# The three projections of the first attention layer as Strassen products

### What is the reference?

```python
def proj(x, W, bias):
    y = x @ W.T + bias
    y = y.reshape(b, s, H, dk, M)
    return jnp.transpose(y, (0, 2, 1, 3, 4))
qh = proj(q, Wq, bq)
kh = proj(k, Wk, bk)
vh = proj(v, Wv, bv)

def interfere(x):
    return x + 0.1 * amp[0] * jnp.einsum('bhsdi,hij->bhsdj', x, interference)
qh, kh, vh = (interfere(qh), interfere(kh), interfere(vh))
```

### What does the change do?

The two stages become one, `project`. For each of keys, queries and values the work is cut into four phases of 512 tokens, and in each phase the 1024 x 1024 weight and the 1024 x 512 operand are cut in 2 x 2 blocks. The eight block products become the seven of Strassen's method in Winograd's form: seven products of 512 outputs x 512 inputs x 256 tokens, each still in three passes. For keys and queries a matmul has 256 columns (tokens), for values 512 (outputs). The normalised and turned x goes to DRAM (`xn0`) and comes back in blocks. Operand sums (T1 to T4) are made on VectorE, but for T1 of the first phase; weight sums S1 and, for the second and third weight, S4 stay on GpSimd. Products that belong to one sum accumulate in one pair of PSUM banks; where a partial sum is used twice, ScalarE (for values VectorE) copies a bank pair to another. Low parts of results are made on VectorE. Folds of the next weight and the turns of x are placed between products. In the first attention stage the places of some buffers and the waits for the last value stores follow; in `ffn0_project1` a wait of ScalarE on the store of x1 moves ahead of three operations.

```diff
+QUADS = ("C11", "C22", "C12", "C21")
...
+    PHASES, WEIGHTS = 12, 3
+    RING, HI_RING, COLS = 10, 3, 2 * P
...
+    keyed = lambda n: n < 8
+    weight = lambda n: n // 4
...
+    TURNS = (5, 7, 8, 10, 11, 13, 14, 15, 32, 33, 34, 35, 37, 38, 39, 41)
...
+        zb, wb, xb, fb = banks[:, 0:2, :], banks[:, 2:4, :], banks[:, 4:6, :], banks[:, 6:8, :]
+        bank_of = {0: zb, 1: zb, 2: wb, 3: zb, 4: xb, 5: wb, 6: xb}
...
+            def combine(n, which):
+                o = {k: source(7 * n + k) for k in range(7)}
+                if which == "T3":
+                    dve.wait_ge(block_in[3], 16 * (n + 1))
+                    dve.wait_ge(block_in[5], 16 * (n + 1))
+                    if n:
+                        dve.wait_ge(mm, product_done(7 * n + 4 - RING))
+                    dve.tensor_tensor(o[4][:], o[5][:], o[3][:], ALU.subtract).then_inc(combined["T3"], 1)
+                if which == "T2":
+                    dve.wait_ge(combined["T3"], n + 1)
+                    dve.wait_ge(block_in[0], 16 * (n + 1))
+                    dve.tensor_tensor(o[2][:], o[4][:], o[0][:], ALU.add).then_inc(combined["T2"], 1)
+                if which == "T1":
+                    dve.wait_ge(combined["T3"], n + 1)
+                    dve.wait_ge(block_in[0], 16 * (n + 1))
+                    dve.tensor_tensor(o[3][:], o[3][:], o[0][:], ALU.subtract).then_inc(combined["T1"], 1)
+                if which == "T4":
+                    dve.wait_ge(combined["T2"], n + 1)
+                    dve.wait_ge(block_in[1], 16 * (n + 1))
+                    if n:
+                        dve.wait_ge(mm, product_done(7 * n + 6 - RING))
+                    dve.tensor_tensor(o[6][:], o[1][:], o[2][:], ALU.subtract).then_inc(combined["T4"], 1)
...
+            def operand_lo(m):
...
+                dve.tensor_tensor(low(m)[:], source(m)[:], chi[m % HI_RING][:].bitcast(F32), ALU.subtract).then_inc(lo_done, 1)
...
+                dve.tensor_tensor(weight_half(wlo[i], h), weight_half(split_source(w, i), h),
+                                  weight_half(whi[i], h).bitcast(F32), ALU.subtract).then_inc(w_lo, 1)
...
+            def result_lo(n, quad):
+                hi, lo = buffers(n, quad)
+                dve.wait_ge({"C22": c22_hi, "C12": c12_hi}[quad], n + 1)
+                dve.tensor_tensor(keys[lo][:].bitcast(F32R), keys[lo][:], keys[hi][:],
+                                  ALU.subtract).then_inc({"C22": c22_lo, "C12": c12_lo}[quad], 1)
+
+            def take(n, i, h):
+                if i == 1 and keyed(n):
+                    dve.wait_ge(c11_hi, 2 * n + h + 1)
+                    if h == 0:
+                        until_free(dve, n, "C11", 1)
+                    hi, lo = buffers(n, "C11")
+                    for q in (2 * h, 2 * h + 1):
+                        a = dve.scalar_tensor_tensor(block_of(lo, q).bitcast(F32R), bank_block(zb, q), first_bias(n, q),
+                                                     block_of(hi, q), ALU.add, ALU.subtract)
+                    a.then_inc(c11_lo, 1)
+                elif i == 6 and keyed(n):
+                    dve.wait_ge(c21_hi, 2 * n + h + 1)
+                    if h == 0:
+                        until_free(dve, n, "C21", 1)
+                    hi, lo = buffers(n, "C21")
+                    dve.tensor_tensor(half_of(n, lo, h).bitcast(F32R), bank_half(n, xb, h), half_of(n, hi, h),
+                                      ALU.subtract).then_inc(c21_lo, 1)
+                elif i in (4, 5):
+                    quad, pair, count = (("C22", xb, c22), ("C12", wb, c12))[i - 4]
+                    dve.wait_ge(mm, product_done(7 * n + i, h))
+                    dve.wait_ge(p5_out, 2 * n + h + 1)
+                    if h == 0 and i == 4:
+                        until_free(dve, n, quad, len(buffers(n, quad)) - 1)
+                    dve.tensor_tensor(half_of(n, buffers(n, quad)[-1], h), bank_half(n, pair, h),
+                                      half_of(n, buffers(n, "C12")[-1], h), ALU.add).then_inc(count, 1)
...
+            LOWS = {0: (), 1: (2,), 2: (3, 4), 3: (5,)}
+            for n in range(PHASES):
+                w, v = n // 4, n % 4
+                for i in range(7):
+                    T = 7 * n + i
+                    if T:
+                        take(*divmod(T - 1, 7), 1)
+                    if T == 0:
+                        for which in ("T3", "T2", "T4"):
+                            combine(0, which)
+                        third_weight(0, 0)
+                        second_weight(0, 0)
+                        fourth_weight(0)
+                    if T == 1:
+                        weight_lo(0, 2, 0)
+                        third_weight(0, 1)
+                        second_weight(0, 1)
+                        fourth_weight(1)
+                    if i == 4 and n + 1 < PHASES:
+                        combine(n + 1, "T3")
+                        combine(n + 1, "T2")
+                    if i == 5 and n + 1 < PHASES:
+                        combine(n + 1, "T1")
+                        combine(n + 1, "T4")
+                    for m in LOWS.get(T, (T + 2,)):
+                        if m < 7 * PHASES:
+                            operand_lo(m)
+                    if T == 1:
+                        weight_lo(0, 2, 1)
+                    if 2 <= T < 6:
+                        for h in range(2):
+                            weight_lo(0, T + 1, h)
+                    if i == 0 and 0 < n <= 8:
+                        result_lo(n - 1, "C12")
+                    if i == 6 and keyed(n):
+                        result_lo(n, "C22")
+                    if v == 3 and w < 2:
+                        if i == 3:
+                            third_weight(w + 1, 0)
+                        if i == 4:
+                            third_weight(w + 1, 1)
+                        if i == 5:
+                            for h in range(2):
+                                second_weight(w + 1, h)
+                                weight_lo(w + 1, 0, h)
+                        if i == 6:
+                            for h in range(2):
+                                weight_lo(w + 1, 4, h)
+                    if v == 0 and w and i < 5:
+                        for h in range(2):
+                            weight_lo(w, (1, 2, 3, 5, 6)[i], h)
+                    for t, tick in enumerate(TURNS):
+                        if T == tick:
+                            normalise(t)
+                        if T == tick - 1:
+                            moments(t)
+                    if n == PHASES - 1 and 2 <= i < 6:
+                        output_weights_lo(2 * i - 4)
+                        output_weights_lo(2 * i - 3)
+                    take(n, i, 0)
...
+            def take(n, i, h):
+                qs = (2 * h, 2 * h + 1)
+                if i == 0 and keyed(n):
+                    act.wait_ge(mm, product_done(7 * n, h))
+                    if n:
+                        act.wait_ge(c12, 2 * n - 1 + h)
+                    for q in qs:
+                        a = act.activation(bank_block(wb, q), bank_block(zb, q), ACT.Identity, bias=first_bias(n, q))
+                    a.then_inc(copied_a, 1)
+                if i == 1 and keyed(n):
+                    act.wait_ge(mm, product_done(7 * n + 1, h))
+                    if h == 0:
+                        until_free(act, n, "C11", 0)
+                    hi = buffers(n, "C11")[0]
+                    for q in qs:
+                        a = act.activation(block_of(hi, q).bitcast(F32R), bank_block(zb, q), ACT.Identity, bias=first_bias(n, q))
+                    a.then_inc(c11_hi, 1)
+                if i == 2 and keyed(n):
+                    act.wait_ge(mm, product_done(7 * n + 2, h))
+                    if n == 0:
+                        act.wait_ge(differences, 1)
+                    else:
+                        act.wait_ge(c21_lo, 2 * n - 1 + h)
+                    for q in qs:
+                        a = act.activation(bank_block(xb, q), bank_block(wb, q), ACT.Identity, bias=deltas[weight(n)][:, q:q + 1])
+                    a.then_inc(copied_b, 1)
+                if i == 3:
+                    act.wait_ge(mm, product_done(7 * n + 3, h))
+                    buf = buffers(n, "C12")[-1]
+                    if h == 0:
+                        until_free(act, n, "C12", len(buffers(n, "C12")) - 1)
+                    act.activation(half_of(n, buf, h), bank_half(n, zb, h), ACT.Copy).then_inc(p5_out, 1)
+                if i == 6:
+                    act.wait_ge(mm, product_done(7 * n + 6, h))
+                    if h == 0:
+                        until_free(act, n, "C21", 0)
+                    buf = buffers(n, "C21")[0]
+                    if keyed(n):
+                        act.activation(half_of(n, buf, h).bitcast(F32R), bank_half(n, xb, h), ACT.Copy).then_inc(c21_hi, 1)
+                    else:
```

(233 more changed lines are left out.)

912 lines of the change are left out of this document (439 added, 473 removed).

### Where does the old version spend its time?

How to read it: one execution, slowest core, us unless ns; L and a number is a source line. 1 busy time by engine, 2 the same in 40 slices (tenths; PEclk the granted TensorE clock), 3 DMA queues, 4 the chain that set the end, 5 groups by cost and what they waited for, 6 DMA issues and landing times. The chain is left out here.

```text
span 1992.5 us, 46921 instructions
## 1 busy us (share of the span) xinstructions
PE 1912.3 (96%) x18846; PEld 1514.7 (76%) x18846; DVE 1053.3 (53%) x1813; ACT 706.5 (35%) x1145; POOL 443.8 (22%) x373
## 2 busy tenths in 40 slices
PE   8999999999998999999999899999799999999998
PEld 8988888888876777777776478888467777777787
DVE  6542322121125555555554566564678888884546
ACT  3221320111013444344344223333456676674211
POOL 0000000000002111111110333334456666651000
PEclk9999999999997999999999999999799999999999
DMA  6423544435277445445452445554754444532444
GB/s 227 147 107 127 169 148 156 148 104 198 86 278 283 165 192 220 170 193 217 166 199 76 165 169 190 189 189 162 219 168 138 145 144 147 152 112 105 144 144 141
DMA packets 171678, 328.74 MB, mean 165 GB/s; under 512 B 58320, under 2 KB 92752, under 8 KB 163344
## 3 DMA queue, kind: packets, MB, share of 16 engines
q1 hardware_dynamic: 169440, 326.05, 46.3%
q10 hardware_dynamic: 2096, 0.61, 0.1%
HBM read 200.25 MB, written 125.83 MB: 164 GB/s over the span
## 5 line engine op out<-in xcount | busy, mean ns | idle before, releaser
L1486 ACT ACTIVATE a_pt<-a_st_bank 128x1024 f32<-128x1024 f32 x128 | 131.2, 1025 | 267.3 <-PE a_st_bank L1535 267.3
L1831 POOL TENSOR_TENSOR a_sm<-a_sm,a_nmax 113x1024 f32<-113x1024 f32 x84 | 159.7, 1908 | 86.0 <-DVE a_nmax L1882 86.0
L1428 DVE TENSOR_REDUCE a_nmax<-a_s_bank 128x8 f32<-128x1024 f32 x122 | 149.2, 1223 | 12.8 <-PE a_s_bank L1523 6.3
L1398 POOL TENSOR_TENSOR wo_xin<-wo_xin,wo_gbias 128x1024 f32<-128x1024 f32 x16 | 38.1, 2382 | 362.1 <-DMA wo_xin<-in_x 362.1
L1876 DVE TENSOR_TENSOR a_sm<-a_s_bank,a_band 113x1024 f32<-113x1024 f32 x84 | 102.6, 1222 | 23.6 <-PE a_s_bank L2127 20.6
L227 PE MATMUL q_qb<-q_xt_hi,wq_hi 128*128 128x512 f32 (+1 forms) x320 | 111.6, 349 | 0.8 <-DVE wq_lo L169 0.8
L227 PE MATMUL q_qb<-q_xt_hi,wq_lo 128*128 128x512 f32 (+1 forms) x320 | 111.0, 347 | 0.0
L227 PE MATMUL q_qb<-q_xt_lo,wq_hi 128*128 128x512 f32 (+1 forms) x320 | 110.9, 347 | 0.0
L2127 PE MATMUL a_s_bank<-a_ks,a_qs 64*49 64x256 f32 x1344 | 96.2, 402 | 14.8 <-DVE a_sm L1876 8.8
L1228 PE MATMUL f_banks<-f_hi,f_xt_hi 128*128 128x512 f32 x256 | 105.7, 413 | 3.7 <-DVE f_x L1124 2.3
L1882 DVE TENSOR_REDUCE a_nmax<-a_sm 113x16 f32<-113x1024 f32 x84 | 102.5, 1220 | 2.9
(11 more groups left out here) (248 smaller groups left out, 4449.0 us busy)
## 6 DMA issues: line engine op xcount, KB each, us to landing
k<-raw SPq DMA_DIRECT2D x64, 256.0 KB, 2.5
a_qs<-q SPq DMA_DIRECT2D x16, 1024.0 KB, 5.5
a_ks<-k SPq DMA_DIRECT2D x16, 1024.0 KB, 7.4
a_vraw<-v SPq DMA_DIRECT2D x32, 304.0 KB
q_xin<-in_x SPq DMA_DIRECT2D x16, 512.0 KB, 4.5
q<-q_out_lo SPq DMA_DIRECT2D x32, 256.0 KB, 2.6
q<-q_out_hi SPq DMA_DIRECT2D x32, 256.0 KB, 2.7
kv_cin<-in_ctxT SPq DMA_DIRECT2D x16, 512.0 KB, 5.0
```

What stands on the lines that cost most here:

```text
L1398: pool.tensor_tensor(xin[:, k, :], xin[:, k, :], gbias[:], ALU.add).then_inc(based, 1)
L1428: dve.tensor_reduce(to, scores[:].rearrange("p b (h x) -> p b h x", h=4), X, ALU.max, negate=True).then_inc(maxed, 1)
L1486: act.activation(pt[:, s % 2], st_bank[:].rearrange("p b (h x) -> p (b h) x", h=4), ACT.Exp).then_inc(expd, 1)
L1831: pool.tensor_tensor(sm[live, k], sm[live, k], nmax[live, k, :].unsqueeze(2).to_broadcast([LIVE, 16, KEYS]), ALU.add).then_inc(shifted, 1)
```

### What were the times without the change?

| what | before |
|---|---|
| median of 3 runs | 1994.83 us (1990.39 to 1995.27) |
| the profiled execution, its own time | 1994.3 us |
| its span | 1992.5 us |
| TensorE (PE) busy in the span | 1912.3 us, 96% |
| VectorE (DVE) busy | 1053.3 us, 53% |
| ScalarE (ACT) busy | 706.5 us, 35% |
| GpSimd (POOL) busy | 443.8 us, 22% |
| mean granted TensorE clock, share of full | 0.986 |

### Faster or slower?

Change in run time: +2.0%.

The kernel became slower: 2031.55 us (median of 4 runs, 2026.97 to 2035.58) against 1992.61 us for the kernel before (4 runs). The ratio is 1.0196, with a 95% interval of 1.0166 to 1.0225.

What follows compares the result with a forecast made beforehand. TensorE's stream of projection matmuls was taken to set the time until about 600 us. It shrinks 50 us, new waits lose 32 and 6 us of old waits go: 24 us less, 1971 us, range 1954 to 1991.

Steps and rivals of the forecast that it cites:

- The stream of matmuls: TensorE's projection matmuls: 0.12 us per narrow, 0.227 us per wide; the stream falls from 525 to 475 us, 50 us less.
- The start: Projection start: operand sums, weight-sum halves and high and low parts before the third product add about 13 us idle.
- The two changes of weight: Projection stage, two places where one tick holds about 10 us of VectorE work: 5 us lost at each.
- The ticks with layer norm, 5 us: Projection ticks with layer norm, where VectorE's work does not fit beside a product: 5 us lost.
- The way to a slower kernel: Chain of sum, high part, low part, bank copy 1 us late in 84 products: about 2030 us; slower had chance 0.08.
- The wait on x1 that moved ahead: At a later stage border, the wait on x1 that moves forward may cost 2 us.
- the gain of 24 us: Whole kernel: 50 us shorter stream, less 32 us of new waits, plus 6 us of today's waits that go.
- the prediction's terms for the stage: Projection stage waits: start 13 us, weight changes 10, layer norm 5, hand-overs between phases 2, against some 6 us going.

### Why was the prediction wrong?

**Main cause.** The change packs the stores of k into phases half as long as before. The new stage stores the same 8 MB of keys for each 512 tokens while TensorE needs only 40 us for such a phase, where before it did a value group in between (about 87 us for the two, 384 wide matmuls of 0.227 us). Every load of the next operand stands in the same in-order queue of SyncE behind these stores, 40 in a phase, and the DMA engines, 43% busy with the queue while the kernel before stored its keys, are 73% busy from 85 to 230 us. So operand blocks, x tiles and a weight row came late, VectorE and then TensorE stood still, and TensorE's idle time in the stage went from 15.6 to 83.8 us. With half as many stores and half the key bytes, all products and sums of the change kept, the kernel took 1981.79 us, against 2031.55 with the change as it is and 1990.87 for the kernel before beside it.

**The stream of matmuls: right.** The prediction took 0.12 us for a narrow and 0.227 us for a wide matmul and got 50 us less to do. The changed kernel shows 0.119 and 0.227 us at full clock.

**The clock: a term that was missing.** Stretches at the granted clock of 0.50, 1.2 GHz, each of which begins in a stall, hold 42.9 us of TensorE's busy time in the stage; there narrow matmuls start 0.21 us apart in place of 0.12. That is about 21 us lost (an estimate, half of the 42.9), and it fits the busy time, which fell by 27.2 us and not by 50. The prediction had no term for it. With it the stage adds up: 50 us less to do, 68.2 us more idle, 21 us at the low clock, so about 40 us longer; measured were 41.0.

**The start: right in kind, three times too large.** The prediction gave the chain of sums and low parts ahead of the third product 13 us more idle time. In the first 70 us, up to the first turn of x, TensorE was idle 14.0 us after and 9.9 us before, 4.2 more. A wait of 4.6 us lies just ahead of the third product, where the prediction put it.

**The two changes of weight: right, a bit small.** The prediction gave 5 us each to the ticks in which VectorE prepares the next weight. They were 5.5 and 7.5 us, and they stayed in every run that relieved the transfers (5.5 and 7.4).

**The ticks with layer norm, 5 us: the step that failed.** The prediction gave 5 us to the products between which x is normalised and turned. TensorE waited 34.2 us for VectorE before these turns, stood a further 4.3 us before the first of them, and the wait for a row of Wq added 13.7 us. The prediction counted the work of VectorE and ScalarE and left the transfers, and their place in the queue, out of the sum altogether. VectorE was not overloaded in the longest stall: it stood idle 16.76 us until an operand block landed, which had been asked for behind ten stores. The part that comes from compute was about right: with half the key bytes and the stores of x left out, 5.6 us of waits were left at the turns (3.2 before the first, where VectorE was busy without a pause, and 2.4). With one more VectorE instruction of 1.2 us ahead of each of the 84 low parts, 102 us in all, the kernel got only 24.4 us longer.

**The way to a slower kernel.** The prediction named it as a chain of sum, high part, low part and copy that runs late by 1 us in each of 84 products, for 2030 us. The time came out so by chance, the mechanism did not: the loss lies in a few long stalls (up to 16.7 us) behind late loads and in the low clock after them, and most of it goes when transfers are taken away. A run with less work for VectorE was not made.

**Queue or bytes.** Both act, and the runs divide them only in part. Issuing the block and x loads and the x stores from ScalarE brought 26 us (2005.81), half as many stores brought 19 us (2012.45), and the two together no more (2013.06), with the DMA engines full for 30 us and more at a time (share 1.01 to 1.04, 330 to 353 GB/s). In this last kernel the blocks of ctx stood behind no store and still took a median of 14.7 us from issue to landing, against 6.2 us in the changed kernel: there the transport took long. ScalarE also lost time to issuing them, so this run does not show that the queue had stopped to matter. Then writing each key part once in place of twice brought a further 31 us (2012.45 to 1981.79), and leaving out the stores of x 6 us more (1975.45). The step with half the bytes also has 12 stores in a phase in place of 20, and its 32 stores of 240 KB were issued faster (median 0.82 us against 1.19), so its 31 us come from the bytes and from what they do to the queue. How much each gives is open: a run with the bytes halved and all 40 stores kept was not made.

**The later stages.** The wait on x1 that moved ahead was given 2 us. The part behind the projections was 8.3 us shorter (1376.7 against 1385.0 us), but with the key bytes halved it was 1385.9 us, so nothing is carried by it. Why it varies was not looked into.

**What is left without the transfers.** With half the key bytes and no stores of x the stage ended 20 us earlier than in the kernel before (587.2 against 607.5 us), close to the gain of 24 us that the prediction had worked out from the compute engines alone. It comes about by other terms: 50 us less to do, 16.5 us more idle (32.1 against 15.6, where the prediction's terms for the stage make 24), and about 12 us lost at the low clock, half of the 23.4 us that TensorE was busy there (an estimate). That kernel took 1975.45 us.

### What carries over to other kernels?

When a stage is made shorter on its busiest engine, divide its bytes and its transfers to issue by the new length, phase by phase; the mean DMA share of the old stage, 0.46, hid what the new key phases would need. Loads that start the next step should not stand behind a burst of stores in one in-order queue, and a part that is written twice for the reader's convenience can be read twice in its place. A wait that ends on VectorE is not VectorE's fault until its own idle time has been looked at.

### What did the runs show of the hardware?

- Issuing got slower when the DMA engines were fuller. The same 32 stores of 240 KB took a median of 1.19 us to issue with all key bytes and 0.82 us with half of them, where the DMA share from 85 to 230 us was 0.82 and 0.61. A load of x from ScalarE's queue took 3.57 us to issue at 109 us, with the engines full.
- Loads from a second queue landed late while the engines were full. With loads on ScalarE's queue and stores on SyncE's, a block of ctx of 512 KB took a median of 14.7 us to land, against 6.2 us where SyncE issued both.
- The row of an issue can hold a wait. One of 4.41 us for a block load on ScalarE's queue was a wait for TensorE for 4.3 us, where the median row is 0.38 us.
- Relieving the issue queue in two ways did not add up (2005.81 and 2012.45 alone, 2013.06 together). The DMA share was 1.01 to 1.04 in three stretches of 30 to 35 us of the run with both, at 330 to 353 GB/s; over 20 us it moved 393 GB/s.
- Gaps cost more than their length: after the one of 16.7 us TensorE ran its next matmuls 0.21 us apart until about 138.5 us, and after the one that ended at 78.2 us the clock was still 0.50 from 80 to 82 us. In the whole stage 42.9 us of busy time lay at 0.50.
